# One transpose per chunk of embeddings, and four row groups that hold four different rows each

**Trace summary.** How to read it: one execution, slowest core, us unless ns; L and a number is a source line. 1 busy time by engine, 2 the same in 40 slices (tenths; PEclk the granted TensorE clock), 3 DMA queues, 4 the chain that set the end, 5 groups by cost and what they waited for, 6 DMA issues and landing times.

```text
span 747.4 us, 13651 instructions
## 1 busy us (share of the span) xinstructions
PE 713.3 (95%) x4741; PEld 390.2 (52%) x4741; DVE 498.2 (67%) x895; ACT 374.3 (50%) x537; POOL 150.9 (20%) x143
## 2 busy tenths in 40 slices
PE   8999999878999999999898899999999999999997
PEld 4444444655666666666553454444544454444443
DVE  2877778696898777887777896984245532554651
ACT  5666667315435435344366665673156722666310
POOL 6000000361221221211103331442023310333000
PEclk9999999998999999999999999999999999999999
DMA  8688885360000001000001110000000000000011
GB/s 266 191 224 273 225 257 193 100 169 1 2 1 2 2 0 57 0 0 0 2 1 49 36 57 28 1 1 12 31 15 0 0 21 36 0 0 1 0 57 56
DMA packets 25768, 44.24 MB, mean 59 GB/s; under 512 B 5216, under 2 KB 7040, under 8 KB 25728
## 3 DMA queue, kind: packets, MB, share of 16 engines
q1 hardware_dynamic: 24448, 39.52, 17.1%
q0 software_dynamic: 1280, 4.20, 2.0%
HBM read 31.12 MB, written 12.58 MB: 58 GB/s over the span
## 4 chain that ended last, share of the span: by engine, by line
PE 85%; DVE 7%; ACT 4%; issue 2%; DMA 1%; POOL 0%; DVEq 0%; ACTq 0%; POOLq 0%
PE p_row L476 15%; PE ps_gate L1549 13%; PE ps_up L1549 12%; PE ps_x L959 9%; PE ps_y L1471 7%; PE ps_den L1048 6%; PE ps_den L1038 2%; PE ps_den L1026 2%; DVE rden L826 2%; PE ps_gate L1479 2%; PE ps_y L1479 2%; PE ps_up L1479 2%; PE ps_s L982 1%; PE ps_x L953 1%; PE p_hid L462 1%
## 5 line engine op out<-in xcount | busy, mean ns | idle before, releaser
L476 PE MATMUL p_row<-h,act_t 128*128 128x512 f32 x256 | 114.6, 596 | 0.0
L1222 POOL TENSOR_TENSOR wqkv_raw<-wqkv_raw 128x512 f32<-128x512 f32 x56 | 76.1, 1360 | 126.6 <-ACT wqkv_raw L1288 126.6
L1549 PE MATMUL ps_gate<-x_hi,w_gu_t 128*128 128x512 f16 x256 | 97.8, 382 | 1.1 <-DVE x_lo L1314 1.1
L1549 PE MATMUL ps_gate<-x_lo,w_gu_t 128*128 128x512 f16 x256 | 98.0, 383 | 0.0
L1549 PE MATMUL ps_up<-x_hi,w_gu_t 128*128 128x512 f16 x256 | 97.3, 380 | 0.0
L1549 PE MATMUL ps_up<-x_lo,w_gu_t 128*128 128x512 f16 x256 | 97.0, 379 | 0.0
L1406 DVE TENSOR_TENSOR hid<-ps_up,wqkv_raw 128x512 f32<-128x512 f32 (+1 forms) x64 | 44.2, 690 | 67.7 <-ACT wqkv_raw L1267 34.7
L476 PEld LDWEIGHTS p_row<-h,act_t 128*128 128x128 f32 x256 | 46.8, 190 | 51.0 <-issue 51.0
L1288 ACT ACTIVATE wqkv_raw<-hid 128x512 f32<-128x512 f32 (+1 forms) x64 | 40.3, 629 | 40.5 <-DVE hid L1406 40.1
L681 ACT COPY scale<-ps_den 128x512 f32<-128x512 f32 x15 | 8.8, 587 | 91.5 <-PE ps_den L1038 91.5
L1249 ACT CAST hn_hi<-hn_f 128x512 f32 (+1 forms) x64 | 39.3, 616 | 25.7 <-DVE hn_f L1321 22.0
(11 more groups left out here) (201 smaller groups left out, 1400.4 us busy)
## 6 DMA issues: line engine op xcount, KB each, us to landing
h<-in_L_ffn_w_gate_up_dram SPq DMA_DIRECT2D x16, 512.0 KB, 6.8
token_table<-h SPq DMA_DIRECT2D x32, 256.0 KB, 3.8
h<-in_L_tok_W_dram SPq DMA_DIRECT2D x7, 1024.0 KB, 8.1
qp_raw<-in_L_ffn_w_proj_dram SPq DMA_DIRECT2D x8, 512.0 KB, 3.7
out_dram<-wo_raw SPq DMA_DIRECT2D x16, 256.0 KB, 2.0
b_bc<-in_L_tok_b_dram SPq DMA_DIRECT2D x8, 256.0 KB, 5.8
h<-in_L_tok_W_dram SPq DMA_DIRECT2D x4, 256.0 KB, 3.9
wqkv_raw<-in_L_attn_Wq_dram SPq DMA_DIRECT2D x1, 1024.0 KB, 6.8
```

The lines of the kernel that those rows point to most:

```text
L476: last = nc.tensor.matmul(p_row[:, j % 2], act_t[:, c % 2, m, j * P:(j + 1) * P], w2[:, c % 2, m], start=(m == 0), stop=(m == KD - 1))
L1222: nc.gpsimd.tensor_tensor(acc, acc, sq[:, b], ALU.add).then_inc(acc_done, 1)
L1549: last = nc.tensor.matmul(bank[:, b], w_gu_t[:, k, bass.ds(col, P)], x[:, m % 2, k], start=(k == 0 and x is x2_hi), stop=(k == KD - 1 and ...
```

**Starting point.**

| what | value |
|---|---|
| time, three runs | 749.32, 749.33, 753.09 us (median 749.33) |
| the profiled execution's own time | 749.18 us |
| its span | 747.4 us |
| mean granted clock of TensorE | 0.993 |
| TensorE busy | 713.3 us, 95% of the span |
| table stage: rows, 256 records of matrix products | 114.6 us busy |
| table stage: hidden product, 64 records | 9.1 us busy |
| table stage: transposes of embeddings, 32 records | 5.3 us busy |
| last addition of the table stage begins | at 138.21 us |
| loads of W1: 4 of 64 KB | 3.5 us from issue to landing |

**Reference program.**

```python
x                      # token ids, 16 x 128
embed_table            # 4096 x 16: 8 codebooks of 512 rows
W1, b1                 # 8 x 16 x 512, 8 x 512
W2, b2                 # 8 x 512 x 512, 8 x 512
def tok(ids):
    embeds = embed_table[ids]
    cb = ids // 512
    for k in range(8):
        h = embeds @ W1[k] + b1[k]
        h = gelu(h)                        # the exact form
        h = h @ W2[k] + b2[k]
        out = out + where(cb == k, h, 0)
    return out
h = tok(x)                                 # 16 x 128 x 512, float32
h = h + attention(layernorm(h))            # 16 heads of 32, 4 key/value heads, causal
h = h + feed_forward(layernorm(h))         # ternary weights, hidden size 2048
```

**Patch.** The embeddings are repeated only twice over, and the four slots of 32 columns of one 128 x 128 block hold four different embedding rows (j = 0 to 3) of each partition. One transpose then puts rows of class j into row group j: each row group has 128 of the 512 rows of the chunk. Every row group therefore needs the whole W1 of the chunk (16 x 512) and runs four matrix products of 128 moving columns, one for each quarter m of the hidden size, in place of one of 512. The loads of W1 are one for each row group; the first chunk's part (32 KB each) comes before W2, the other seven chunks' (224 KB each) come behind the second W2 load, and the hidden product of the second chunk waits for them. `p_hid` is now ordered by j, so the gelu reads four pieces of 128. GpSimd repeats chunk 0 in a small copy and chunks 1 to 7 in one more. Four ternary buffers of the table stage move into memory that holds `w_proj_t` later.

```diff
--- before.py
+++ after.py
@@ -114,7 +114,7 @@
 def token_table_phase(nc, block, signal, x_ids, ids, emb, W1, b1, W2, b2, w_gu, Wq, Wk, Wv, Wo, table, ident, identb, w_gu_t, h,
                       bq, bk, bv, bo, rope_dram, bqkv, bo_bc, rope, ones, den_ones, spread, nm_s, const_in, consts, gathered,
                       row_done, q_tr, q_stored, wqkv_lo_done, wo_lo_done,
-                      wqkv_raw, wo_raw, wqkv_hi, wqkv_lo, wo_hi, wo_lo, mask_s, mask_t, NB, T, V, E, CB, D, VC, KD, RB, H2, KV, HD, NG, REP, **_):
+                      wqkv_raw, wo_raw, wqkv_hi, wqkv_lo, wo_hi, wo_lo, early, mask_s, mask_t, NB, T, V, E, CB, D, VC, KD, RB, H2, KV, HD, NG, REP, **_):
 
 
     ROWG = 32
@@ -130,9 +130,9 @@
         ps = lambda name, shape, dt=F32: ctx.enter_context(nc.psum_tensor(name, shape, dt))
         warm_s = sb("warm_s", [P, 1])
         emb_nat = sb("emb_nat", [P, CB, RB, E])
-        emb_rep = sb("emb_rep", [P, 2, RB, P // E, E])
-        w1_t = sb("w1_t", [P, CB, P])
-        emb_t = sb("emb_t", [P, 2, VC])
+        emb_rep = sb("emb_rep", [P, CB, RB, ROWG // E, E])
+        w1_t = sb("w1_t", [P, CB, D])
+        emb_t = sb("emb_t", [P, 2, P])
         b1_nat = sb("b1_nat", [CB * KD, P])
         b1_t = sb("b1_t", [P, CB * KD])
         w2 = h[:, 4:4 + 2 * KD].rearrange("p (b k) n -> p b k n", b=2)
@@ -145,19 +145,18 @@
         q_sum = sb("q_sum", [P, G])
         q_scale = sb("q_scale", [P, 2, G], BF16)
         q_full = sb("q_full", [P, 2, QW], BF16)
-        q_diff = sb("q_diff", [P, QW], BF16)
-        q_val = sb("q_val", [P, QW], BF16)
-        q_keep = sb("q_keep", [P, QW], BF16)
-        q_out = sb("q_out", [P, 2, QW], BF16)
+        q_diff, q_val, q_keep = (early[:, i * QW:(i + 1) * QW] for i in (1, 2, 3))
+        q_out = early[:, 4 * QW:6 * QW].rearrange("p (b w) -> p b w", b=2)
         p_hid = ps("p_hid", [P, KD, VC])
         p_row = ps("p_row", [P, 2, D])
-        p_emb = ps("p_emb", [P, VC])
+        p_emb = ps("p_emb", [P, P])
         p_q = ps("p_q", [P, 8, P], BF16)
 
         ident_ready, ident_step = sem("ident_ready"), sem("ident_step")
         emb_spread = sem("emb_spread")
         mask_step = sem("mask_step")
         emb_in, w1_in, b1_in, ids_in = sem("emb_in"), sem("w1_in"), sem("b1_in"), sem("ids_in")
+        w1_rest = sem("w1_rest")
         emb_tr, emb_done = sem("emb_tr"), sem("emb_done")
         b1_tr, b1_ready = sem("b1_tr"), sem("b1_ready")
         w2_first = [sem(f"w2_first{m}") for m in range(KD)]
@@ -226,13 +225,15 @@
             sp.dma_start(b1_nat[:], b1.rearrange("c (m p) -> (c m) p", p=P)).then_inc(b1_in, 16)
             sp.dma_start(emb_nat[:].rearrange("p c j e -> p c (j e)"),
                          emb.rearrange("(c p j) e -> p c (j e)", p=P, j=RB)).then_inc(emb_in, 16)
-            for m in range(KD):
-                sp.dma_start(w1_t[ROWG * m:ROWG * m + E], W1[:, :, m * P:(m + 1) * P].rearrange("c e h -> e c h")).then_inc(w1_in, 16)
+            for j in range(RB):
+                sp.dma_start(w1_t[ROWG * j:ROWG * j + E, 0], W1[0]).then_inc(w1_in, 16)
             for m in range(KD):
                 sp.dma_start(w2[:, 0, m], w2_rows[:, 0, m]).then_inc(w2_first[m], 16)
             load_b2(0)
             load_gate_up(0)
             load_w2(1)
+            for j in range(RB):
+                sp.dma_start(w1_t[ROWG * j:ROWG * j + E, 1:], W1[1:].rearrange("c e h -> e c h")).then_inc(w1_rest, 16)
             load_gate_up(1)
             load_b2(1)
             for s in range(NT):
@@ -265,14 +266,16 @@
             pool.wait_ge(ident_step, 2)
             nc.gpsimd.tensor_copy(identb[:], ident[:]).then_inc(ident_ready, 1)
 
-            def spread_embedding(c):
-
-                wait(pool, emb_tr, c - 1)
-                nc.gpsimd.tensor_copy(emb_rep[:, c % 2], emb_nat[:, c].unsqueeze(2).to_broadcast([P, RB, P // E, E])).then_inc(emb_spread, 1)
+            def spread_embeddings(c0, c1):
+
+                n = (c1 - c0) * RB
+                nc.gpsimd.tensor_copy(emb_rep[:, c0:c1].rearrange("p c j r e -> p (c j) r e"),
+                                      emb_nat[:, c0:c1].rearrange("p c j e -> p (c j) e").unsqueeze(2)
+                                      .to_broadcast([P, n, ROWG // E, E])).then_inc(emb_spread, 1)
 
             pool.wait_ge(emb_in, 16)
-            spread_embedding(0)
-            spread_embedding(1)
+            spread_embeddings(0, 1)
+            spread_embeddings(1, CB)
             nc.gpsimd.memset(mask_s, 0.0)
             nc.gpsimd.memset(mask_t, 0.0).then_inc(ident_step, 1)
             pool.wait_ge(ident_step, 3)
@@ -293,9 +296,6 @@
                 nc.gpsimd.memset(den_ones[:, r, r * COPIES:(r + 1) * COPIES], 1.0)
             nc.gpsimd.affine_select(out=spread[:], in_=spread[:], compare_op=ALU.not_equal, fill=1.0, base=0,
                                     pattern=[[-COPIES, REP], [-HD, NG], [0, HD]], channel_multiplier=1).then_inc(consts, 1)
-            for c in range(2, CB):
-                spread_embedding(c)
-
             pool.wait_ge(ids_in, 16)
             for s in table_out:
                 pool.wait_ge(s, 16 * CB)
@@ -319,7 +319,7 @@
                 act.wait_ge(hid_done, c + 1)
                 wait(act, row_mm, RB * (c - 1))
                 col = c * KD + m
-                nc.scalar.activation(act_t[:, c % 2, m], p_hid[:, m], ACT.Gelu, bias=b1_t[:, col:col + 1]).then_inc(gelu_done, 1)
+                nc.scalar.activation(act_t[:, c % 2, m].rearrange("p (j t) -> p j t", j=RB), p_hid[:, :, m * P:(m + 1) * P], ACT.Gelu, bias=b1_t[:, col:col + 1]).then_inc(gelu_done, 1)
 
             def ternary_abs(u):
                 act.wait_ge(q_in[u % 2], 16 * (u // 2 + 1))
@@ -448,18 +448,20 @@
 
             def transpose_embedding(c):
 
-                pe.wait_ge(emb_spread, c + 1)
+                pe.wait_ge(emb_spread, min(c, 1) + 1)
                 wait(pe, emb_done, c)
-                for j in range(RB):
-                    last = nc.tensor.transpose(p_emb[:, j * P:(j + 1) * P], emb_rep[:, c % 2, j].rearrange("p r e -> p (r e)"), ident[:])
-                last.then_inc(emb_tr, 1)
+                nc.tensor.transpose(p_emb[:], emb_rep[:, c].rearrange("p j r e -> p (j r e)"), ident[:]).then_inc(emb_tr, 1)
 
             def hidden(c):
                 pe.wait_ge(emb_done, c + 1)
                 wait(pe, gelu_done, KD * c)
+                if c == 1:
+                    pe.wait_ge(w1_rest, 16 * RB)
                 for m in range(KD):
-                    part = slice(ROWG * m, ROWG * m + E)
-                    last = nc.tensor.matmul(p_hid[:, m], w1_t[part, c], emb_t[part, c % 2], start=True, stop=True)
+                    for j in range(RB):
+                        part = slice(ROWG * j, ROWG * j + E)
+                        last = nc.tensor.matmul(p_hid[:, j, m * P:(m + 1) * P], w1_t[part, c, m * P:(m + 1) * P],
+                                                emb_t[part, c % 2], start=True, stop=True)
                 last.then_inc(hid_done, 1)
 
             def row(c, j):
```

**Predicted.** The prediction took TensorE to bound the table stage. Savings of 2.3 us (transposes) and 1.3 us (start) against 1.6 us added (hidden products) summed to -2.0 us, so 747.3 us, range 744.9 to 751.0.

**Effect.** New time over old: 1.0146, so slower.

The kernel after took 762.09 us in the median of 4 runs (760.23 to 763.50); the kernel before, in runs beside it, 751.21 us. The ratio is 1.0146, 95% interval 1.0112 to 1.0179: slower by about 1.5%, where I had forecast a small gain.

What follows compares the result with a forecast made beforehand.

Steps and rivals of the forecast that it cites:

- The step that failed: Before the second hidden product: the later W1 load, 0.9 MB in a busy stretch, may hold it back up to 1 us, once.
- The transposes: Between two rows of the table stage: one transpose at about 0.11 us replaces 0.44, saving 0.33 in each of seven chunks, 2.3 us.
- The hidden product: In each of eight chunks: 32 shorter records take 1.28 us instead of 1.07, adding 0.2 us each, 1.6 us in all.
- the way to 753.3 us: Weight loads within a row group do not overlap products: hidden product 1.9 us, 6.6 us more; slower by over 0.5%: chance 0.10.
- The start: Before the first row: a quarter of transposes and copy saves 1.2 us if W1 is there; shorter GpSimd copy adds 0.1 to 0.2.
- slack: In the table stage: engines other than TensorE have slack, so only what TensorE saves or adds moves the end directly.

**Why the prediction was wrong.**

I had forecast 747.3 us, with a range of 744.9 to 751.0: 2.3 us less for transposes and 1.3 us less at the start, against 1.6 us more for the hidden products. The kernel took 762.09 us, against 751.21 us before.

**The main cause.** The change replaced four early loads of W1 (64 KB each, one for each row group) by small early ones and a late block of 0.9 MB in four loads, each into 16 neighbouring partitions, ahead of the second hidden product. TensorE waited 10.6 us for the last of them. With these late loads left out the kernel was at 0.9967 of the kernel before; with the same loads spread over the stage, 128 KB at a time and a chunk or more ahead, at 0.9970 (0.9952 to 0.9988); with the block it was at 1.0146 (1.0112 to 1.0179). So the whole loss comes from the block, and the new form of the products and transposes carries none of it.

**Why the block was so slow.** The data rate fell from about 400 to 70 to 172 GB/s for 12.6 us. Reading from four other regions of memory changed nothing (761.70 us in one run). Spreading the same bytes over 112 partitions gave 203 to 293 GB/s and 753.50 us; sixteen partitions at a distance of eight gave 211 to 265 GB/s and 754.93 us. Each of the last two was run once as well, and the rates and the beginning of the product in their traces, not their times, carry the reading. In these runs the rate hangs on which partitions a load writes, not on how many or on the source. About 7.6 us of the delay (28.47 against 20.85 us for the beginning of the second hidden product) is this; 2.8 us is the wait that remained with 112 partitions. That it is for the 0.9 MB in a full queue is argued, not shown.

The Trainium skill, page "SBUF — State Buffer", section "Door 1: The DMA port swizzle", says that partitions 0 to 15 lie on 4 of 16 ports and measures 104 GB/s for them at 1 MiB, and that a partition 32 further on uses the same port. The traces agree with that: most slices of the slow stretch lie between 90 and 150 GB/s, and the strided load, which by its map reaches twice as many ports, was about twice as fast (251 GB/s in the mean of the ten slices from 14.3 us on, against 122). They do not bear out the map further: 112 neighbouring partitions reach all 16 ports by it and got 258 GB/s in the same slices, hardly more than the strided load, and no run here shows why. Other transfers are mixed into all three means.

**The step that failed** was the late load of W1. I put it as "may hold the second hidden product back by up to 1 us, once", and left even that out of the sum. I had costed the late load by its bytes in a busy queue, and not by where it writes, four groups of sixteen neighbouring partitions. Its price was 10.6 us of waiting, ten times the term, and about 3.4 us of low clock behind the wait, which the forecast did not have at all. The trace before had only loads of 64 KB into such groups (3.5 us from issue to landing each, four in parallel), which do not show a rate.

**The wait cost more than its length.** TensorE stood idle from 17.8 to 28.5 us, and the granted clock fell from full to half in it. The second hidden product took 2.09 us where it takes 1.10 at the full clock, and the two rows behind it 9.38 us where two take 6.92 in the next chunk: 3.4 us more. From the end of the table stage the profiles differ by 151.08 - 138.21 = 12.87 us. Of this 11.30 is the later beginning of the second hidden product, 3.3 the low clock (against 1.07 and 7.06 us there before), and six chunks give back 6 x 0.30 = 1.8. The remaining 1.4 us of the span come after the stage, where the first attention projections took 6.03 us against 4.44 before. The granted clock was 0.76 in this stretch (164 to 171 us) and 1.00 in the one before (150 to 157). They took 6.04 us in the profile of the kernel without the late loads as well, but 4.50 us in the one with the same block read from other memory, and 4.46 us with the loads spread over the stage. So this difference comes and goes and can't be laid to the load.

**The transposes: right.** I expected one transpose at 0.11 us in place of four at 0.44. It took 0.11 us (40.39 + 3.49 = 43.88, and the row begins at 43.99).

**The hidden product: put too high.** I feared that thirty-two records with a weight load each would cost 1.28 us for 1.07, and 1.9 at worst. They took 1.10 us: four times as many weight loads cost 0.03 us, so they hide behind the products almost wholly, and the way to 753.3 us that I feared most did not come. A chunk went from 49.47 - 33.12 = 16.35 to 16.06 us, in every kernel and chunk in which nothing waited.

**The start: the right size, but only at the full clock.** A quarter of the transposes and of the copy was to save 1.2 us or more. The first hidden product did begin 1.35 us earlier (6.18 us against 7.53), but took 2.09 us against 1.14, and eight records of filler products took 2.08 us against 1.16, as at half the clock; the first row began at 10.06 us against 9.63. The timeline of TensorE in the kernel after (start us, duration us, work):

```profile
6.18 2.09 PE L463 MATMUL p_hid<-emb_t,w_t 16*128 16x128 f32 x32 [0.45 <-ACT emb_t L316]
...
8.20 2.08 PE L493 MATMUL p_row<-ident 128*128 128x128 f32 x8
```

The first hidden product took 2.09 us as well in three of the experiments' kernels: with 112 partitions and with one chunk at a time, with lead and without. In the other three it took 1.17 us (loads from other memory), 1.17 us (stride of eight) and 1.27 us (no late loads), and there the first row began at 8.3 to 8.5 us, 1.2 to 1.3 us earlier than before, as forecast. TensorE's work up to this row is the same in all six and in the kernel after. The clock tells them apart: the first record of the granted clock in a trace, at full, stands at 5.9 to 6.9 us in the kernel before and in the three fast starts, and at 10.7 to 13.6 us in the four slow ones. (The view by stretches prints 1.00 ahead of the first record, which here is not to be trusted.) Why the full clock comes late in some profiled executions wasn't tried, and stays open. In the kernel after nothing hangs on it, since the second hidden product waited for the load: with the loads from other memory TensorE was ready 2.3 us earlier and the product still began at 28.49 us.

**What would have made the forecast right.** Without the stall, the sum was about -2 us. The two kernels without it measured -0.30% and -0.33%, -2.3 and -2.5 us of 751.45. That the sum comes so near is in part luck: the hidden products cost 8 x 0.03 = 0.2 us more and not 1.6, while the 1.3 us at the start come only when the full clock is there early, and part of them was lost again. Without the late loads the second hidden product began 1.5 us earlier than before, but the third only 0.74 us, because a row waited for VectorE, to which I had given slack. The table stage ended 2.2 us earlier there; with the loads spread over the stage it ended at 138.30 us in the profile, 0.1 us later than before.

**What to carry to other kernels.**

When a layout change repeats a small operand for several row groups, cost its loads by the partitions that they write, not only by their bytes: while four loads of 224 KB into blocks of 16 neighbouring partitions were under way, the data rate was about a third of that around them (122 against 400 GB/s), and they held up the gate weights behind them in the queue. Load only what the next step needs, a chunk or more ahead, and issue it in front of the program's waits that belong to other buffers; one chunk at a time without lead made the kernel 6% slower, with lead 0.3% faster. And count a wait of TensorE with the low clock behind it: here 10.6 us of idling cost about 3.4 us more.

**What the runs showed of the hardware.**

- A load into 16 neighbouring partitions held the data rate at 70 to 172 GB/s; into 16 partitions eight apart, or into 112, the same bytes flowed at 203 to 293 GB/s (other transfers are mixed into all these rates), against about 400 GB/s of the full-width loads around them.
- Thirty-two float32 records of 16 x 128 weights and 128 moving columns over four row groups took 1.10 us, eight of 512 moving columns 1.07 us: four times as many weight loads were nearly free.
- TensorE went to half the clock during the 10.6 us of idling (granted clock 1.00 at 18 to 20 us, 0.50 at 22 to 24 us), and it was still at half with the work back: the granted clock was 0.50 at 32 to 34 us, with work again from 28.5 us on, and two rows took 9.38 us for 6.92.
- A trace can begin its record of the clock late: the stretches of the kernel after read 1.00 from 0 to 12 us, while 32 float32 records took 2.09 us there and 1.10 us later.
